# A graph attention layer on one core: the first one-hot of a later group ahead of the copy of queries

**Trace summary.** How to read it: one execution, slowest core, us unless ns; L and a number is a source line. 1 busy time by engine, 2 the same in 40 slices (tenths; PEclk the granted TensorE clock), 3 DMA queues, 4 the chain that set the end, 5 groups by cost and what they waited for, 6 DMA issues and landing times.

```text
span 2741.7 us, 44520 instructions
## 1 busy us (share of the span) xinstructions
PE 1639.1 (60%) x11693; PEld 1434.3 (52%) x11694; DVE 1452.8 (53%) x2484; ACT 1102.3 (40%) x1814; POOL 1588.9 (58%) x1584
## 2 busy tenths in 40 slices
PE   7565555556666776665444655555566666666645
PEld 6454454445555565554433555545456555556534
DVE  9654444445556555565453444444455655655544
ACT  3233233333544444544242333333345454545423
POOL 0445556555656666666635555555656665666663
PEclk9676778777888767777666776776787877777766
DMA  2433334333434444444423333333333443444442
GB/s 67 132 116 115 98 115 131 116 115 116 124 119 123 124 130 123 126 138 125 131 75 106 120 113 112 118 115 117 118 118 119 132 123 117 124 132 123 137 126 86
DMA packets 120302, 322.97 MB, mean 118 GB/s; under 512 B 31460, under 2 KB 43685, under 8 KB 120171
## 3 DMA queue, kind: packets, MB, share of 16 engines
q0 software_dynamic: 75072, 205.10, 25.6%
q1 hardware_dynamic: 44292, 115.07, 13.2%
q10 hardware_dynamic: 838, 1.60, 0.2%
HBM read 313.45 MB, written 9.73 MB: 118 GB/s over the span
## 4 chain that ended last, share of the span: by engine, by line
another core or an unknown queue 27%; DVE 20%; issue 18%; PE 14%; ACT 12%; DVEq 7%; ACTq 2%; DMA 0%; SPq 0%
DVE dots L1092 6%; PE ps L1345 6%; PE ps L1363 6%; DVE prod L1082 4%; ACT prod L708 3%; DVEq L390 3%; ACT dist L699 2%; DVEq L356 2%; ACT hotT L702 1%; ACT L666 1%; DVE q_parts L845 1%; ACTq L356 1%; DVE not_nan L1094 1%; DVE hot L998 1%
## 5 line engine op out<-in xcount | busy, mean ns | idle before, releaser
L563 POOL DMA_INDIRECT kv<-kv_tab,src_idx x1564 | 1585.1, 1013 | 1123.6 <-PE ps L1363 466.0
L1363 PE MATMUL ps<-msg,hot 128*128 128x136 f32 x3896 | 748.6, 362 | 370.2 <-DVE acc L993 253.8
L1363 PEld LDWEIGHTS ps<-msg,hot 128*128 128x128 f32 x3896 | 690.3, 262 | 432.4 <-issue 223.2
L1345 PE MATMUL ps<-q_parts,hotT 128*128 x5844 | 561.3, 265 | 588.3 <-ACT hotT L702 349.8
L1345 PEld LDWEIGHTS ps<-q_parts,hotT 128*128 x5844 | 483.1, 120 | 665.7 <-issue 646.1
L708 ACT ACTIVATE prod<-ps 128x1024 f32<-128x1024 f32 (+1 forms) x198 | 200.4, 1012 | 831.0 <-remote 695.2
L1082 DVE TENSOR_TENSOR prod<-kv,prod 128x1024 f32<-128x1024 f32 (+1 forms) x198 | 239.5, 1210 | 499.7 <-ACT prod L708 421.0
L998 DVE SCALAR_TENSOR_TENSOR hot<-dst_col,neg_base,ps 128x1024 f32<-128x1024 f32 (+1 forms) x246 | 311.9, 1268 | 194.7 <-issue 113.7
L1114 DVE TENSOR_TENSOR msg<-kv,ps 128x1024 f32<-128x1024 f32 (+1 forms) x198 | 238.9, 1207 | 106.0 <-issue 67.5
L699 ACT ACTIVATE dist<-dst_rows,neg_node 128x1024 bf16<-128x1024 int32 x246 | 282.0, 1146 | 25.3 <-ACT hotT L702 12.8
L702 ACT ACTIVATE hotT<-dist 128x1024 bf16 x246 | 259.9, 1056 | 44.2 <-ACT dist L699 37.3
(11 more groups left out here) (216 smaller groups left out, 990.2 us busy)
## 6 DMA issues: line engine op xcount, KB each, us to landing
dst_rows<-in_dst SPq DMA_DIRECT2D x194, 512.0 KB
kv<-kv_tab,src_idx POOLq DMA_INDIRECT x1564
kv_tab<-qkv SPq DMA_DIRECT2D x25, 128.0 KB
kv_tab<-qkv SPq DMA_DIRECT2D x3, 768.0 KB
out_tab<-z SPq DMA_DIRECT2D x24, 64.0 KB
out<-out_tab SPq DMA_DIRECT2D x1, 1498.5 KB
hot<-in_L_gnn_W SPq DMA_DIRECT2D x2, 256.0 KB
w<-in_L_gnn_W SPq DMA_DIRECT2D x2, 256.0 KB
```

Source lines behind the costliest of these rows:

```text
L563: pool.indirect_dma_start(kv[:, u, c, :], None, kv_tab[l][:, :], bass.IndirectOffsetOnAxis(ap=src_idx[:, c, at(g)], axis=0)).then_inc(kv_i ...
L1345: last = MM(qd[:, c * P:(c + 1) * P], hotT[:, bass.ds(pr % 2, 1), c * P:(c + 1) * P], q_parts[:, at(t), k * D:(k + 1) * D], start=first an ...
L1363: last = MM(agg, hot[:, u % 2, c, :], msg[:, u % 2, c, :], start=(c == 0), stop=(c == nch - 1))
```

**Old kernel.**

| | us |
|---|---|
| time before, median of 3 runs | 2737.61 (2711.33 to 2743.64) |
| profiled execution, its own time | 2744.12 |
| its span | 2741.7 |
| PE busy | 1639.1 (60%) |
| POOL busy | 1588.9 (58%) |
| DVE busy | 1452.8 (53%) |
| ACT busy | 1102.3 (40%) |
| POOL, indirect DMAs of L563: waiting for the sums of L1363 | 466.0 |
| ACT L699, `dist`, mean of one (246 of them) | 1.146 |
| ACT L702, `hotT`, mean of one (246) | 1.056 |
| ACT L708, copy of queries, mean of one (198) | 1.012 |

**Computes.**

```python
src = jnp.concatenate([edge_index[0], loops])
dst = jnp.concatenate([edge_index[1], loops])
for l in range(L):
    xn = _layernorm(x, ln1_g[l], ln1_b[l])
    ...
    q, k, v = ...                                     # (n, 8, 16) each, from xp
    att = jnp.einsum('ehd,ehd->eh', q[dst], k[src]) / scale
    att = jnp.nan_to_num(jnp.clip(att, -50.0, 50.0), ...)
    m = jax.ops.segment_max(att, dst, num_segments=n)
    ex = jnp.exp(att - m[dst])
    s = jax.ops.segment_sum(ex, dst, num_segments=n)
    alpha = ex / (s[dst] + 1e-16)
    msg = (v[src] * alpha[:, :, None]).reshape(-1, D)
    aggr = jax.ops.segment_sum(msg, dst, num_segments=n)
    x = x + (aggr @ Wo[l] + bo[l])
    h = jax.nn.gelu(_layernorm(x, ln2_g[l], ln2_b[l]) @ W1[l] + b1[l], approximate=False)
    x = x + (h @ W2[l] + b2[l])
```

**Change tried.** ScalarE's one-hots of a group are split in two: that of the first pair, and those of further pairs. In each group the first one-hot of g+2 now stands ahead of the copy of the queries of g+1, and the further ones stay behind it, in an If and a loop. The six groups that stood unrolled ahead of the first loop are taken into that loop.

```diff
-                def one_hots(word, d, r, n):
+                def one_hot(pr, shift, r):
+
+                    t = tile_of(act, pr, shift)
+                    act.wait_ge(hotT_ready[l], pr + 1)
+                    nc.scalar.activation(dist[:, :], dst_rows[:, r, :], ACT.Abs, bias=neg_node[:, at(t)]).then_inc(dist_done[l], 1)
+                    act.wait_ge(dist_done[l], pr + 1)
+                    act.wait_ge(hotT_used[l], pr + 1)
+                    nc.scalar.activation(hotT[:, bass.ds(pr % 2, 1), :], dist[:, :], ACT.Relu, bias=1.0, scale=-1.0).then_inc(hotT_ready[l], 1)
+
+                def first_one_hot(word, d, r, n):
+
+                    act.wait_ge(rows_in[l][r], 16 * (n + 1))
+                    one_hot(word(d - 1)[0], word(d)[1], r)
+
+                def further_one_hots(word, d, r):
 
                     a = word(d - 1)[0]
                     b, shift = word(d)
-                    act.wait_ge(rows_in[l][r], 16 * (n + 1))
-                    with act.Fori(a, b) as pr:
...
+                    with act.If(b > a + 1):
+                        with act.Fori(a + 1, b) as pr:
+                            one_hot(pr, shift, r)
...
+                    if not isinstance(g, int) or g + 2 < NG:
+                        first_one_hot(word, d + 2, r, n)
                     if not isinstance(g, int) or g + 1 < NG:
                         copy_q(g + 1, word(d + 1)[0])
                     if not isinstance(g, int) or g + 2 < NG:
-                        one_hots(word, d + 2, r, n)
-
-                for g in range(TURN):
-                    edge_group(word, g, g, g, (g + 2) % ROWS, (g + 2) // ROWS)
-                with act.Fori(1, 2 * FIRST_SLOT // TURN) as i:
+                        further_one_hots(word, d + 2, r)
+
+                with act.Fori(0, 2 * FIRST_SLOT // TURN) as i:
```

More of the change, by code:

```diff
@@ L720, in _ @@
                 word = pair_words(act, 0)
-                one_hots(word, 0, 0, 0)
+                first_one_hot(word, 0, 0, 0)
+                further_one_hots(word, 0, 0)
                 if l == 0:
                     fold_kept(1)
+                first_one_hot(word, 1, 1, 0)
                 copy_q(0, word(0)[0])
-                one_hots(word, 1, 1, 0)
+                further_one_hots(word, 1, 1)
                 def edge_group(word, d, g, u, r, n, slot=None):
```

**Effect.** The edit cost 1.5% of the run time.

| | before | after |
|---|---|---|
| time, median of 10 runs, us | 2735.38 (2711.33 to 2743.74) | 2773.00 (2763.86 to 2782.22) |
| ratio | | 1.0153, 95% interval 1.0121 to 1.0184 |
| span of the profiled execution, us | 2741.7 | 2765.8 |
| ACT busy, us | 1102.3 | 1098.1 |
| POOL waiting for the sums, us | 466.0 | 554.0 |

What follows compares the result with a forecast made beforehand. It took groups without a slot to be bound by a loop of ScalarE's copy and one-hot and TensorE's gather, 12.1 us. Of TensorE's 349.8 us wait for one-hots it took off 150 us: 2590 us, between 2480 and 2690.

Steps and rivals of the forecast that it cites:

- The one-hot moves into ScalarE's idle time: ScalarE ahead of the copy: the first one-hot fills idle time, 7.4 us in groups without a slot, 695.2 us over the kernel.
- The 695.2 us of idle time: ScalarE's idle time ahead of the copy of queries, over the whole kernel, into which the first one-hot was to go.
- In groups with a slot the swap gains 0 to 1.4 us a slot: One-hot and copy change places behind a table load; multiplication some 2.3 us later, yet 0 to 1.4 us counted for 48 slots.
- strongest way to the other side: Copy 2.3 us late behind table loads in all 48 slots, nothing back from earlier gathers: 2848 us; slower given 0.07.
- Without a slot up to 1.9 us a group, 190 us: About 102 groups of both layers: 2.4 us leave the loop, but GpSimd's DMAs keep the gain to at most 1.9 us each.
- one loop from one pair of copies: Groups without a slot: ScalarE's copy and one-hot, then TensorE's gather, 12.1 us from copy to copy, 9.7 us after the change.
- The bound from TensorE's wait for one-hots, 349.8 us: TensorE's whole wait for one-hots limits the gain; somewhat under half of it, 150 us, was taken.

**Why the prediction was wrong.**

It forecast 2590 us, between 2480 and 2690, and the kernel took 2773.00 us against 2735.38 before, 1.5% more.

The main cause is one place. In the groups that carry a slot, every second copy of queries stands directly behind ScalarE's table load. There ScalarE was never idle before the copy (0.01 us on average, 44 of 44 in the trace), while the gather that the copy needs had ended 8.2 us earlier by the records, and 2.7 us or more earlier by the trace's semaphore events. A first one-hot, 2.2 us, put ahead of that copy delays it by its full length: from the end of the exponentials of that group to the copy it took 10.1 and 9.8 us in the two layers before, 12.2 and 12.1 us after. VectorE's product and scores wait for the copy, and the next exponentials wait for the scores. With the one-hot ahead of the copy in these groups alone, the kernel took 2769.31 us against 2689.86 us before on the same chip, a ratio of 1.0276; with it ahead everywhere but there, 0.9883. The product of the two, 1.016, is the whole change, 1.0153, within the 0.5 to 0.8% to which each is known.

Step by step:

- *The one-hot moves into ScalarE's idle time.* Right at first in groups without a slot, where it was idle 6.8 us before the copy; but only in part after the change, as the last step says. The 695.2 us of idle time that the prediction quoted for the whole kernel were a sum over groups of three kinds, though, and in one of them there was none. There the one-hot had been hidden already, behind the copy, while VectorE worked on what the copy had delivered; the change took it out of that shadow and left ScalarE idle in its place (4.1 us in the slot shown, waiting for the scores).
- *In groups with a slot the swap gains 0 to 1.4 us a slot.* This is the step that failed, in its sign: the stages with a slot lost 66 us, 1.4 us a slot. The prediction saw the multiplication start 2.3 us later, but counted a gain, without a row that would pay for the delay. An earlier gather couldn't pay for it: the copies behind the table load weren't waiting for their gathers, and the copies of the other groups of a slot, which were (3.5 us of idle time before), came only 0.5 us earlier after the exponentials (4.3 us against 4.8). With the one-hot moved ahead only at the copies behind the table loads, these other copies came 2.0 us earlier than with every one-hot behind, but VectorE, still busy with other work, began its multiplication 3.1 us after their end in place of 1.0. The prediction's own strongest way to the other side, 2.3 us lost in each of 48 slots, described the mechanism; it gave it a low chance, put the loss above the 1.4 us measured, and left out the gain elsewhere.
- *Without a slot up to 1.9 us a group, 190 us.* The direction was right, the size was not: the two traces show 44 us, and with the one-hot ahead only in these groups the kernel was 33 us below the before of its chip (0.9866, interval 0.9805 to 0.9926). The prediction took one loop from one pair of copies as the rule. Counted over groups 4 to 34 of both layers, only 34 of 62 gathers had started on the one-hot as the last thing that they needed; the other 28 started straight behind a sum of TensorE. After, 40 of 62 follow a sum and 22 the copy. From the end of a copy to the next gather it took 3.8 us before, 2.7 after, and the copy then came later behind the gather's last recorded matmul, 5.0 us on average against 4.1. The bound from TensorE's wait for one-hots, 349.8 us, was used at nearly half, 150 us; a wait that is taken away is given back where the next one is almost as late. In layer 1's first 36 groups TensorE had waited for one-hots and for `acc`

```profile
PE ps L1345 <- ACT hotT L702: 75.5, 20, 8.2
...
PE ps L1363 <- DVE acc L993: 43.2, 24, 5.2
```

  before (waiter <- releaser: us, times, longest), and after

```profile
PE ps L1374 <- DVE acc L1004: 79.0, 26, 10.4
...
PE ps L1356 <- ACT prod L717: 43.9, 11, 5.7
```

  so 75.5 us of one wait became 35.8 + 43.9 us of two others.
- *What holds the groups without a slot now is open in part.* In the trace after the change, 44 of their 100 copies started without any idle time of ScalarE, 2.7 us on average and 120 us in total after the semaphore event of the gather that they needed, 42 of them directly behind the one-hot that now stands ahead. Before, 4 copies did so, 6 us in total. So in nearly half of these groups, too, the one-hot stands in the way of a copy that could start; what that costs wasn't measured by itself. Letting TensorE's sums go on without waiting for `acc`, by a second PSUM bank, did not set the gain free: on top of that the order was worth 12 us, inside the scatter. The copies go on waiting for gathers whose matmuls have ended in the records. The Trainium skill, "Perfetto Trace Analysis", section "Tensor Engine Instruction (MATMUL, LD_WEIGHTS)", says that the profiler's end of a matmul is an estimate and that the semaphore is updated after PSUM has acknowledged the writes. The trace agrees that the recorded end isn't the release: before the change the copies started 4.1 us after it on average. Why it is that much wasn't tried.

**What to carry to other kernels.**

Before moving an instruction ahead of another on an in-order engine, look at the idle time directly ahead of that other one, for each kind of group by itself: where it is zero, the whole length of the moved instruction goes onto whatever the other one feeds, and where the moved instruction stood before may have been free. A total of idle time over a program says nothing on that. And take a wait's total as a bound only after asking, for each of its occurrences, how late the next thing would have come.

**What the runs showed of the hardware.**

TensorE's completions can reach the other engines later than the ends that the profile records (which are modelled), and together. In the trace before, the last matmul of a gather, the first of a sum and the last of that sum have recorded ends of 448.85, 449.94 and 451.56 us; the trace's semaphore events put their three increments at 455.15, 455.19 and 455.34 us, and the copy that waited for the first one started at 455.17. In 11 of the 123 gathers of layer 1 the increment follows the recorded end by under 0.03 us. The copy's "remote" waits, 117 before the change, end with this lag: there the copy starts 4.7 us after the recorded end on average. Here is one after the change: the gather's matmuls stand at 436.15, the sum that follows them at 439.34, and the copy comes at 443.71, after an idle time that the profile can't name.

```profile
436.15 2.06 PE L1356 MATMUL ps<-q_parts,hotT 128*128 x24
...
439.34 2.12 PE L1374 MATMUL ps<-msg,hot 128*128 128x136 f32 x16 [1.13 <-DVE msg L1125]
...
443.71 1.02 ACT L717 ACTIVATE prod<-ps 128x1024 f32<-128x1024 f32 x1 [3.08 <-remote]
```

Two chips also differed: the same kernel before took 2735.38 us on the one and 2689.86 us on the other, 1.7% apart, more than the change itself.
